# Cross-attention ahead of a routed feed-forward network: value products one pair behind the scores, output projection pair by pair, probability transposes by key chunk

### Which function is being tuned?

```python
# x (8, 256, 256), context (8, 120, 256); per batch, in float32:
def xattn(ctx, xln):                        # xln = layernorm(x)
    xm, lat = layer_norm(ctx, g, b), layer_norm(xln, g2, b2)
    q = lat @ Wq                            # 16 heads of 64
    k, v = split(concat([xm, lat], 1) @ Wkv)        # 376 keys
    attn = softmax(q @ k.T * 64 ** -0.5)            # for each head
    return (attn @ v) @ Wout
x = x + xattn(ctx_1024, layernorm(x))
# routed feed-forward: top 2 of 8 experts for each token
h = silu(z @ w1[i]) * (z @ w3[i])           # z = layernorm(x), 256 -> 1024
x = x + sum_i weight_i * (h @ w2[i])
```

### What was edited?

The value products of a pair are computed one step behind its scores, at the end of the step, rather than two steps behind and right after the next scores. The transposes are grouped by chunk of 128 keys (three groups of four, in one bank) instead of by queries. The freed bank accumulates the output projection, to which each pair adds its six matmuls two steps after its scores; `oT` keeps two pairs instead of eight. The orders of ScalarE's and VectorE's work follow, and one part of the value projection moves from step 0 into step 7 of the batch before.

```diff
-        probsT = sb("probsT", [P, 2, KC, NQ], fp32, attn)
+        probsT = sb("probsT", [P, KC, 2, NQ], fp32, attn)
-        oT = sb("oT", [P, PAIRS, 2, NQ], fp32r, attn)
+        oT = sb("oT", [P, 2, 2, NQ], fp32r, attn)
-        TRANS = psum[:, 4:6, :].rearrange("p a n -> p (a n)")[:, 0:2 * KC * P]
+        TRANS, ACC = banks[4], banks[5]
-        ITEMS = [[(0, "av"), (1, "k"), (2, "q")] for _ in range(PAIRS)]
-        ITEMS[0] += [(3, ("v", 0, 1)), (3, ("v", 0, 2))]
-        ITEMS[1] += [(3, ("o", c)) for c in range(QC)]
+        ITEMS = [[(0, "k"), (1, "q")] for _ in range(PAIRS)]
+        ITEMS[0] += [(2, ("v", 0, 2))]
         for c in range(KC):
-            ITEMS[2 + c] += [(3, ("v", 1, c))]
-        ITEMS[6] += [(3, ("x", 0, d)) for d in range(DC)]
-        ITEMS[7] = [(0, "av"), (2, "k"), (2, "q"), (3, ("v", 0, 0))]
+            ITEMS[1 + c] += [(2, ("v", 1, c))]
+        ITEMS[6] += [(2, ("x", 0, d)) for d in range(DC)]
+        ITEMS[7] += [(2, ("v", 0, 0)), (2, ("v", 0, 1))]
+        for q in range(PAIRS):
+            ITEMS[q] += [(3, "av")]
...
# ScalarE, one step
-                if stage_on(b, q, 0):
-                    exponentials(s, 0, q % 2)
+                now = stage_on(b, q, 0)
+                if now:
+                    for h in range(2):
+                        exponential(s, 0, h, q % 2)
                 for item in items[0]:
-                    heads_hi(b, q - 2, item)
-                if stage_on(b, q, 0):
-                    exponentials(s, 1, q % 2)
+                    proj_hi(*item, (q + 1) % 2)
+                if now:
+                    exponential(s, 1, 0, q % 2)
...
                 for item in items[1]:
                     proj_hi(*item, (q + 1) % 2)
-                if last_batch and q in (5, 7):
-                    gates_exp((q - 5) // 2)
+                if now:
+                    exponential(s, 1, 1, q % 2)
                 for item in items[2]:
                     proj_hi(*item, (q + 1) % 2)
                 for item in items[3]:
-                    proj_hi(*item, (q + 1) % 2)
+                    heads_hi(b, q - 1, item)
...
# VectorE
-            def transposed(s, c):
-
-                dve.wait_ge(trans_done, QC * s + c + 1)
+            def transposed(s, k):
+
+                dve.wait_ge(trans_done, KC * s + k + 1)
                 wait(dve, av_done, 2 * s)
-                nc.vector.tensor_copy(probsT[:, :, :, c * P:(c + 1) * P].rearrange("p h k n -> p (h k) n"),
-                                      TRANS.rearrange("p (a n) -> p a n", n=P)).then_inc(pT_ready, 1)
+                nc.vector.tensor_copy(probsT[:, k, :, :], TRANS.rearrange("p (h n) -> p h n", h=2)).then_inc(pT_ready, 1)
...
-                if stage_on(b, q, 0):
-                    for c in range(QC):
-                        maxima(s, c, q % 2)
+                now, prev = stage_on(b, q, 0), stage_on(b, q, 1)
+                if now:
+                    maxima(s, 0, q % 2)
+                if prev and more:
+                    transposed(s - 1, 0)
+                if now:
+                    maxima(s, 1, q % 2)
                 between(0)
-                if stage_on(b, q, 1):
-                    transposed(s - 1, 0)
-                if stage_on(b, q, 0):
+                if now:
                     reciprocal_sums(s, 0, q % 2)
-                for item in items[0]:
-                    heads_lo(b, q - 2, item)
-                if stage_on(b, q, 0):
-                    reciprocal_sums(s, 1, q % 2)
+                if not more:
+                    if prev:
+                        transposed(s - 1, 0)
+                    for item in items[0]:
+                        evacuate(*item, s + 1, (q + 1) % 2)
+                if prev:
+                    transposed(s - 1, 1)
+                if more:
+                    for item in items[0]:
+                        evacuate(*item, s + 1, (q + 1) % 2)
+                between(1)
                 for item in items[1]:
                     evacuate(*item, s + 1, (q + 1) % 2)
-                between(1)
+                if now:
+                    reciprocal_sums(s, 1, q % 2)
+                between(2)
+                if prev:
+                    transposed(s - 1, 2)
                 for item in items[2]:
                     evacuate(*item, s + 1, (q + 1) % 2)
-                between(2)
-                if stage_on(b, q, 1):
-                    transposed(s - 1, 1)
                 for item in items[3]:
-                    evacuate(*item, s + 1, (q + 1) % 2)
+                    heads_lo(b, q - 1, item)
...
# TensorE
-            def transpose_probs(b, q, c):
+            def transpose_probs(b, q, k):
                 s = b * PAIRS + q
-                pe.wait_ge(probs_ready, QC * s + c + 1)
-                wait(pe, pT_ready, QC * s + c)
+                if k == 0:
+                    pe.wait_ge(probs_ready, QC * (s + 1))
+                wait(pe, pT_ready, KC * s + k)
                 for h in range(2):
-                    for k in range(KC):
-                        at = (h * KC + k) * P
+                    for c in range(QC):
+                        at = (h * QC + c) * P
...
-                pe.wait_ge(pT_ready, QC * s + QC)
+                pe.wait_ge(pT_ready, KC * s + KC)
...
+            def output_projection(b, q):
+
+                s = b * PAIRS + q
+                bb, p = b + q // PAIRS, q % PAIRS
+                pe.wait_ge(oT_ready, s + 1)
+                if isinstance(s, int) and s == 0:
+                    pe.wait_ge(wo_ready, 1)
+                if p == 0:
+                    wait(pe, x1_ready, bb)
+                for c in range(QC):
+
+                    ins = split_product(ACC[:, c * D:(c + 1) * D], lambda a: oT[:, q % 2, a, c * P:(c + 1) * P],
+                                        lambda a: wo_s[:, a, p, :], p == 0 and c == 0, p == PAIRS - 1 and c == QC - 1,
+                                        skip_group_check=True)
+                ins.then_inc(out_done, 1)
...
                 if now:
                     for c in range(QC):
                         scores(b, q, c)
-                for item in items[0]:
-                    v_times_probs(b, q - 2, item, lefts.pop(0))
...
                 if prev:
                     transpose_probs(b, q - 1, 0)
+                if q % PAIRS == PAIRS - 1 and items[0]:
+                    pe.wait_ge(kvT_ready, DC * (items[0][0][3] + 1))
+                for item in items[0]:
+                    project(*item, (q + 1) % PAIRS, lefts.pop(0))
+                if prev:
+                    transpose_probs(b, q - 1, 1)
                 for item in items[1]:
                     project(*item, (q + 1) % PAIRS, lefts.pop(0))
...
+                if last:
+                    output_projection(b, q - 2)
+                if prev:
+                    transpose_probs(b, q - 1, 2)
                 for item in items[2]:
                     project(*item, (q + 1) % PAIRS, lefts.pop(0))
...
                 for item in items[3]:
-                    project(*item, (q + 1) % PAIRS, lefts.pop(0))
+                    v_times_probs(b, q - 1, item, lefts.pop(0))
```

More of the change, by code:

```diff
@@ L201, in split_product @@
             return ins
-        ITEMS = [[(0, "av"), (1, "k"), (2, "q")] for _ in range(PAIRS)]
-        ITEMS[0] += [(3, ("v", 0, 1)), (3, ("v", 0, 2))]
-        ITEMS[1] += [(3, ("o", c)) for c in range(QC)]
+        ITEMS = [[(0, "k"), (1, "q")] for _ in range(PAIRS)]
+        ITEMS[0] += [(2, ("v", 0, 2))]
         for c in range(KC):
-            ITEMS[2 + c] += [(3, ("v", 1, c))]
-        ITEMS[6] += [(3, ("x", 0, d)) for d in range(DC)]
-        ITEMS[7] = [(0, "av"), (2, "k"), (2, "q"), (3, ("v", 0, 0))]
-        AHEAD = DC + 3
+            ITEMS[1 + c] += [(2, ("v", 1, c))]
[3 more added lines that the diff above has]
+            ITEMS[q] += [(3, "av")]
+        AHEAD = DC + 4
         DONE = len([item for item in sum(ITEMS, []) if item[1] != "av"])
-        STEADY = AHEAD - QC
         assert len(sum(ITEMS, [])) % 2 == 0
-        ROUTING = {3: {1: [("g", 0)], 2: [("l", 0)], 3: [("g", 1)]},
[4 rows of a table removed]
+        ROUTING = {3: {0: [("g", 0)], 1: [("l", 0)], 2: [("g", 1)]},
[4 rows of a table added]
         ROUTE_AT = {(5, 1): (0, (0, 1)), (5, 2): (0, (2, 3)), (5, 3): (0, (4, 5)), (6, 0): (0, (6, 7)),
@@ L245, in final_items @@
             start = sum(ITEMS[:3], [])
-            after = (STEADY + len(start) - 3, len(start) + STEADY)
+            after = (AHEAD + len(start) - 3, AHEAD + len(start) - 1)
             for q in range(3, last_q + 1):
@@ L249, in final_items @@
                 for at in range(PLACES):
-                    own = [what for place, what in (ITEMS[q] if q < PAIRS - 1 else ITEMS[0][0:1] if q < PAIRS + 2 else [])
+                    own = [what for place, what in (ITEMS[q] if q < PAIRS - 1 else [(3, "av")] if q < PAIRS + 1 else [])
                            if what[0] != "x" and place == at]
@@ L261, in step_items @@
```

(119 more changed lines are left out.)

### What did one profiled run look like?

The page is one execution under the profiler, slowest core; times in us unless marked ns, Lnnn a source line. Parts: engine busy times, 40 slices in busy tenths (PEclk is TensorE's granted clock), DMA queues, the critical chain, the costliest instruction groups (busy, mean ns, idle before and its releaser), DMA issues.

```text
span 1062.0 us, 21712 instructions
## 1 busy us (share of the span) xinstructions
PE 933.2 (88%) x6240; PEld 770.7 (73%) x6241; DVE 577.1 (54%) x1258; ACT 412.2 (39%) x1026; POOL 469.1 (44%) x487
## 2 busy tenths in 40 slices
PE   2899989999899899998998617998998999999994
PEld 2677767667677677776777415887887888888883
DVE  5676775766757757667558732432333333343341
ACT  3555555564645545555543102221221222222220
POOL 4475665766756758667554850111111111111111
PEclk9999999999999999999988757998998999999998
DMA  6535555554656456455554587364754856461113
GB/s 197 170 117 162 172 203 185 173 178 142 214 178 216 151 172 218 165 170 199 182 174 159 190 290 237 79 206 128 220 160 116 246 141 166 106 190 30 26 19 94
DMA packets 82627, 173.67 MB, mean 164 GB/s; under 512 B 6984, under 2 KB 52104, under 8 KB 82568
## 3 DMA queue, kind: packets, MB, share of 16 engines
q1 hardware_dynamic: 68152, 157.51, 45.5%
q0 software_dynamic: 7296, 9.47, 5.1%
q10 hardware_dynamic: 7152, 6.35, 2.2%
HBM read 92.26 MB, written 83.15 MB: 165 GB/s over the span
## 4 chain that ended last, share of the span: by engine, by line
PE 64%; DMA 11%; DVE 10%; ACT 7%; issue 6%; SPq 0%; POOLq 0%; DVEq 0%; POOL 0%; ACTq 0%
PE psum L199 44%; DMA W<-split_weights 10%; ACT probs L688 6%; PE psum L1259 6%; PE psum L1247 5%; PE psum L1274 5%; DVE negmax L969 3%; PE psum L1369 3%; DVE oT L990 2%; DVE xin L869 1%; PE psum L1203 1%; DVE probsT L982 1%; DVE rinv L976 1%; DMA stage<-in_L_xattn_Wkv 1%; PE psum L1347 1%
## 5 line engine op out<-in xcount | busy, mean ns | idle before, releaser
L199 PE MATMUL psum<-W,xgT 128*128 x960 | 244.6, 412 | 12.6 <-issue 11.6
L199 PEld LDWEIGHTS psum<-W,xgT 128*128 128x128 f32 x960 | 185.4, 196 | 56.7 <-issue 14.1
L623 POOL DMA_INDIRECT x_scratch<-y_sb,y_row x40 | 62.4, 1561 | 357.5 <-DVE y_sb L1148 357.5
L568 POOL TENSOR_TENSOR probs<-probs,rinv 128x752 f32<-128x752 f32 x128 | 181.7, 1441 | 60.1 <-DVE rinv L976 59.7
L688 ACT ACTIVATE probs<-psum,negmax 128x376 f32<-128x376 f32 x256 | 145.0, 577 | 74.8 <-DVE negmax L969 74.8
L472 POOL TENSOR_TENSOR stage<-stage 128x1024 fp32r<-128x1024 f32 x46 | 109.4, 2378 | 105.3 <-ACT stage L674 105.3
L982 DVE COPY probsT<-psum 128x768 f32<-128x768 f32 x128 | 121.8, 951 | 48.0 <-PE psum L1259 47.6
L969 DVE TENSOR_REDUCE negmax<-psum 128x2 f32<-128x752 f32 x128 | 114.4, 935 | 46.5 <-PE psum L1247 45.5
L199 PEld LDWEIGHTS psum<-W,gT 128*128 128x128 f32 x960 | 115.2, 188 | 5.4 <-issue 1.9
L199 PE MATMUL psum<-W,gT 128*128 x960 | 116.1, 277 | 1.7 <-DVE gT L1135 1.7
L1142 DVE TENSOR_TENSOR g_sb<-psum,act_h 128x512 f32<-128x512 f32 x80 | 55.0, 687 | 105.7 <-PE psum L199 105.7
(11 more groups left out here) (147 smaller groups left out, 1133.5 us busy)
## 6 DMA issues: line engine op xcount, KB each, us to landing
split_weights<-stage SPq DMA_DIRECT2D x48, 1024.0 KB, 4.9
W<-split_weights SPq DMA_DIRECT2D x96, 512.0 KB, 4.7
stage<-in_L_ffn_w SPq DMA_DIRECT2D x48, 512.0 KB, 5.9
slot_rows<-filler SPq DMA_DIRECT2D x8, 2193.0 KB, 9.9
xg<-slot_rows ACTq DMA_DIRECT2D x40, 129.0 KB, 3.3
xin<-in_x SPq DMA_DIRECT2D x8, 256.0 KB, 3.5
stage<-in_L_xattn_Wkv SPq DMA_DIRECT2D x2, 1024.0 KB, 9.1
x<-in_x SPq DMA_DIRECT2D x8, 256.0 KB, 2.7
```

The lines of the kernel that those rows point to most:

```text
L199: ins = nc.tensor.matmul(outp, stationary(a), moving(b), start=first and n == 0, stop=last and n == 2, **kw)
L568: nc.gpsimd.tensor_tensor(both_heads, both_heads, rinv[:, q % 2, 2 * c:2 * c + 2].unsqueeze(2).broadcast_to([P, 2, NKV]), ALU.mult).then_i ...
L623: nc.gpsimd.indirect_dma_start(out=sum_dram, out_offset=bass.IndirectOffsetOnAxis(ap=y_row[:, par, :], axis=0), in_=y_sb[:, par, :], in_of ...
```

### How long did it take before?

| what | before |
|---|---|
| time, median of 3 runs | 1054.61 us (1053.12 to 1055.4) |
| the profiled execution | 1063.79 us, span 1062.0 us |
| PE busy | 933.2 us, 88% |
| DVE busy | 577.1 us, 54% |
| ACT busy | 412.2 us, 39% |
| POOL busy | 469.1 us, 44% |
| PE busy in 40 to 440 us (attention) | 371.7 us of 400 us |

### What happened to the run time?

New time over old: 1.022, so slower.

| what | before | after |
|---|---|---|
| median | 1054.62 us (1053.12 to 1055.4, 4 runs) | 1077.54 us (1076.34 to 1078.98, 4 runs) |
| after over before | | 1.022, 95% interval 1.0202 to 1.0237 |
| the profiled execution | 1063.79 us, span 1062.0 us | 1077.18 us, span 1075.4 us |
| mean granted TensorE clock of the profiled execution | 0.955 | 0.944 |
| PE busy | 933.2 us | 931.3 us |

The change costs 22.9 us. The predicted time was 1059 us, with a range up to 1074 us. TensorE does the same 6240 matmuls. The profiled execution of the kernel before took 9.2 us more than its median, and part of that lies in the feed-forward part: from its first transposes to the end it took 420.6 us in that trace, with a granted clock of 0.95 from 660 to 860 us, and 415.2 us (0.96) in the trace of the kernel after.

What follows compares the result with a forecast made beforehand. TensorE was taken to set the attention's pace. New waits of 6.0 us a batch, 1.3 us more than before, cost 10 us over eight batches; about 5 us return at the end: +5 us, 1059 us, range 1043 to 1074.

Steps and rivals of the forecast that it cites:

- the term for the pair that transposes the next input: Value product directly behind the input transposes, GpSimd's z and VectorE's affine step ahead of it: 3.3 us of wait, not 1.1.
- The removed waits: In the attention, q projection's 0.41 us wait for attention output (3.3 us a batch) and scores' 0.35 us for q go.
- The value product's wait in the two pairs where no value projection fills the gap: Value product waits 1.1 us for the 512-column copy (0.65 us) behind the last exponential, in two pairs of eight: 2.3 us.
- The first transposes waiting for both normalized chunks: First transposes of a pair catch up with GpSimd's two normalized chunks (2.84 us): 0.4 us of new wait a batch.
- The end of the attention, 5 us back: Last pair finishes one step earlier, 6 instead of 12 output matmuls left, 4.5 us of other output projection out of its way.

### Why was the prediction wrong?

**The main cause.** The changed kernel took 1077.54 us instead of 1054.62 us because the value product of one pair in eight now stands directly behind the transposes of the next batch's input. TensorE waits 1.74 us for the normalized input z and 2.41 us for its PSUM bank, out of which the transposed input is being copied, where it waited 1.07 us in all, and then runs at half clock for several microseconds, seven times. Shown both ways: with the input transposes moved behind the value product alone the changed kernel took 1054.15 us (23.4 us less), and with the value product moved ahead of the scores in that pair alone the kernel before took 1075.31 us (21.4 us more). Of the 22.9 us, the half clock is about 12: with twenty useless transposes in the wait, which bring the value product no sooner, the changed kernel took 1065.29 us.

**The step that failed: the term for the pair that transposes the next input.** The prediction gave it "3.3 us of wait there instead of 1.1". The mechanism was right (GpSimd finishes z late, 6.9 us behind that pair's scores instead of 5.9; VectorE's affine step lies behind it, and no scores stand in between), the size was not: the waits are 4.15 us. Above all, a wait was priced at its own length. The slower matmuls behind it were never priced: value product 2.21 instead of 1.52 us, scores 2.17 instead of 1.30 us, 1.6 us a batch in the trace, and 2.1 to 2.7 us in three of the seven. Without the 12 us of half clock the kernel took 1065.29 us, inside the predicted range of 1043 to 1074 us. The wait that was 0.85 us too short makes 6 us over seven batches and the half clock 12 us, and 18 us is the distance from the predicted 1059 us to the measured time. That the other terms nearly cancel is luck, since several of them were off, as told below. The trace of the kernel before has no case of this in the attention's steady part: its waits of at most 1.1 us left the clock at 1.00.

**The removed waits: right.** The q projection's wait for the attention output, 0.41 us a pair, is gone, as is the scores' wait for q. They were even worth a little more: from the start of the k projection to the next group on TensorE 1.69 us passed before (for instance 515.54 to 517.23 us), of which 1.27 us were the projection; now 1.11 us pass (290.69 to 291.80 us). The start-to-start distance fell by 0.58 us, 0.17 us more than the wait: without the wait the next group starts ahead of the modelled end of the k projection. Over eight pairs that is 1.4 us a batch more than predicted.

**The value product's wait in the two pairs where no value projection fills the gap: right.** Predicted 2.3 us a batch, measured 1.16 and 0.78 us, 1.9 us together. The copy of 512 columns, put at 0.65 us, took 0.69 us.

**The first transposes waiting for both normalized chunks, 0.4 us a batch: not there.** That wait was 0.3 us in total over 400 us. Instead, in two pairs a batch, the second group of transposes waits for VectorE's copy of the first: 2.3 us in total over the same stretch. In these pairs VectorE also finishes the batch before (adding the attention to x) or takes the statistics of the next input. They took 8.9 and 8.6 us from scores to scores where like ones took 8.0, 1.5 us a batch together, of which these waits explain 0.45 us. That was missed.

**The end of the attention, 5 us back: not there.** The prediction counted TensorE's work in the last steps, which does not set that time. GpSimd scatters the routed rows one after the other, and the feed-forward part starts when they have landed. Timelines of before, and then of after, the first scatter and the feed-forward part's first transposes:

```profile
583.83 1.19 POOL L554 DMA_INDIRECT slot_rows<-xn_all,slot_of  x1 [0.66 <-POOL xn_all L536]
641.44 0.66 PE L1347 MATMUL psum<-ident,xg 128*128 128x128 f32 x2 [23.43 <-DMA xg<-slot_rows]
```

```profile
602.76 1.19 POOL L554 DMA_INDIRECT slot_rows<-xn_all,slot_of  x1 [0.66 <-POOL xn_all L536]
660.23 0.66 PE L1351 MATMUL psum<-ident,xg 128*128 128x128 f32 x2 [21.50 <-DMA xg<-slot_rows]
```

57.6 us passed before and 57.5 us after; in the four further kernels 56.6 to 58.2 us. What TensorE saved behind the first scatter changed nothing.

**What stays of the rest of the change.** With the input transposes moved behind the value product, all the other parts (one step behind, pair-by-pair output projection, three transpose groups) together make no measurable difference to the kernel before: ratio 1.0001, interval 0.9976 to 1.0026. In the trace of that kernel a batch takes 68.2 us, 1.0 us less than before, and the feed-forward part starts 5.8 us earlier than in the trace of the kernel before; its median does not show this. Where it goes was not found: the runs of both kernels spread over 8.5 to 10.6 us, and one of each was profiled. A hint, no more, is the mean granted clock: 0.956 to 0.963 in the ten runs with the input transposes moved, 0.962 to 0.968 in the 19 runs of the kernel before. With z computed ahead of the weight split the changed kernel took 1055.82 us, but its runs spread from 1047.9 to 1063.85 us; that the half clock, which came in some batches and not in others, makes this spread is likely but only argued.

### What carries over to other kernels?

Price a wait of TensorE by what comes behind it as well: here a wait of 0.4 us cost 0.6 us and one of 1.1 us left the clock at 1.00, while behind waits of 2.3 to 2.7 us the clock fell in 20 of 21 batches, which cost another 1.5 to 2.7 us each time. An item that starts a long chain on other engines (transpose, copy, split) belongs ahead of work that needs neither its bank nor its result, not ahead of an item that does; moving it by one place was worth 23 us here. A shared bank is enough to make the wait, as the value product never read what it waited for. Before counting a saving at the end of a stage, look for the chain that starts the next stage.

### What did the runs show of the hardware?

- The granted clock fell to 0.50 behind a single wait of 2.30 us (the kernel before with the value product moved ahead of the scores, all seven batches), though TensorE had been busy at full clock up to the input transposes. Behind a wait of 2.69 us it fell in six of seven batches and held in one of the same run. Behind 1.07 us (kernel before) and 1.18 us (changed kernel with the input transposes moved) it never fell in the steady part, nor behind the wait of 1.74 us for z where useless transposes filled the time behind it.
- The clock came back while TensorE worked: 0.50 from 301 to 303 us and 0.91 from 303 to 305 us in the changed kernel.
- Useless transposes are a fair tool to tell a wait's own cost from that of the clock: 20 of them, 2.35 us of TensorE's time a batch, made the changed kernel 12.2 us faster.
